# Ranks of the first group, the way of the graph output, and the places of the weight scales in a fused GNN and MoE kernel

**Profile.** One profiled execution on the slowest core, in us unless ns is written; L12 is line 12 of the kernel. 1 busy time (PEld: TensorE's weight loads), 2 busy tenths in 40 slices (PEclk: granted clock), 3 DMA queues, 4 the chain that ended last, 5 costly groups with the idle time before them and its releaser, 6 DMA issues.

```text
span 434.1 us, 11094 instructions
## 1 busy us (share of the span) xinstructions
PE 304.6 (70%) x3010; PEld 261.0 (60%) x3011; DVE 321.6 (74%) x759; ACT 291.4 (67%) x607; POOL 276.1 (64%) x302
## 2 busy tenths in 40 slices
PE   0564265999498405149699999999999999998000
PEld 0443143897295204038588888988988989887000
DVE  6666947806049669719838988988888889888897
ACT  2575294536920077039758999988989989999950
POOL 2015777777777788776766766766667667577400
PEclk9999999955766555559979999999999999999755
DMA  6899111111111111175574444444444444449996
GB/s 173 223 331 275 43 57 43 55 51 49 49 50 55 53 55 37 49 153 108 122 114 103 86 93 90 97 97 98 91 96 98 96 92 103 96 117 328 304 297 189
DMA packets 101954, 51.19 MB, mean 118 GB/s; under 512 B 64332, under 2 KB 96538, under 8 KB 101926
## 3 DMA queue, kind: packets, MB, share of 16 engines
q1 hardware_dynamic: 93286, 33.99, 32.8%
q0 software_dynamic: 8640, 16.87, 13.1%
HBM read 19.18 MB, written 23.14 MB: 98 GB/s over the span
## 4 chain that ended last, share of the span: by engine, by line
PE 42%; POOL 26%; issue 12%; DVE 8%; SPq 5%; DMA 4%; ACT 2%; ACTq 0%; DVEq 0%; POOLq 0%
POOL pool L532 26%; PE hidden L1314 20%; PE bank L1335 13%; PE bank L1332 7%; DVE res L1156 4%; SPq L450 2%; DMA pool<-rows,pos 2%; DMA shared<-pool 1%; DVE stats L875 1%; SPq L436 1%; DMA res<-in_x_dram 1%; PE bank L1220 1%; SPq L461 1%; ACT hidden L697 1%; SPq L430 1%
## 5 line engine op out<-in xcount | busy, mean ns | idle before, releaser
L582 POOL DMA_INDIRECT picked<-shared,kept x142 | 139.9, 985 | 60.2 <-issue 43.3
L532 POOL DMA_INDIRECT pool<-rows,pos x128 | 132.0, 1031 | 64.2 <-issue 37.2
L697 ACT ACTIVATE hidden<-hidden,b1T,scl 128x256 f32<-128x256 f32 x284 | 135.3, 537 | 23.6 <-PE hidden L1314 21.1
L1314 PE MATMUL hidden<-shared,w1p 128*128 128x256 f16 x852 | 112.3, 280 | 13.4 <-DMA shared<-pool 10.4
L1335 PE MATMUL bank<-w2p,shared 128*128 x1136 | 106.8, 220 | 0.0
L1332 PE MATMUL bank<-w2p,shared 128*128 x568 | 101.7, 221 | 2.3 <-DVE shared L1110 2.2
L1314 PEld LDWEIGHTS hidden<-shared,w1p 128*128 x852 | 79.8, 100 | 31.3 <-issue 20.7
L1110 DVE SCALAR_TENSOR_TENSOR shared<-hidden,scl,shared 128x1024 f16<-128x1024 f32 x71 | 91.1, 1284 | 7.4
L1335 PEld LDWEIGHTS bank<-w2p,shared 128*128 128x128 f16 x1136 | 88.6, 99 | 1.2
L1101 DVE TENSOR_SCALAR shared<-hidden,scl 128x512 f16<-128x512 f32 x71 | 53.2, 750 | 14.8 <-ACT hidden L697 9.6
L1220 PE MATMUL bank<-ident,xt 128*128 128x128 f32 x64 | 22.8, 460 | 58.1 <-ACT xt L624 58.1
(11 more groups left out here) (209 smaller groups left out, 331.7 us busy)
## 6 DMA issues: line engine op xcount, KB each, us to landing
res<-in_x_dram SPq DMA_DIRECT2D x8, 512.0 KB, 7.4
rows<-picked SPq DMA_DIRECT2D x8, 512.0 KB, 7.9
out_dram<-res SPq DMA_DIRECT2D x16, 256.0 KB, 4.0
picked<-shared,kept POOLq DMA_INDIRECT x142
w1f<-in_L_ffn_W_dram SPq DMA_DIRECT2D x1, 2048.0 KB, 10.8
w2f<-in_L_ffn_W_dram SPq DMA_DIRECT2D x4, 512.0 KB, 10.2
pool<-rows,pos POOLq DMA_INDIRECT x128, 2.3
w1f<-picked SPq DMA_DIRECT2D x4, 512.0 KB
```

The source lines that it names most:

```text
L532: po.indirect_dma_start(pool, bass.IndirectOffsetOnAxis(ap=pos[:, g, b, which:which + 1], axis=0), rows[:, g, b, :], None).then_inc(landed ...
L582: po.indirect_dma_start(picked, bass.IndirectOffsetOnAxis(ap=kept[:, n, a:a + 1], axis=0), ob[:, n, a, :], None, bounds_check=2 * N - 1, o ...
L697: ins = act.activation(hidden[k % 3][:, c * UNIT:(c + 1) * UNIT], hidden[k % 3][:, c * UNIT:(c + 1) * UNIT], ACT.Gelu, bias=b1T[:, bass.ds ...
L1314: mm = pe.matmul(o, w1p[:, bass.ds(w + (2 * c + wa) * P, P)], bT[:, k, xa, :], start=(m == 0), stop=(m == 2))
```

**Timings so far.**

| what | value |
|---|---|
| median of 3 runs | 434.95 us |
| the profiled execution, own time | 435.82 us |
| its span | 434.1 us |
| PE busy | 304.6 us (70%) |
| DVE busy | 321.6 us (74%) |
| ACT busy | 291.4 us (67%) |
| POOL busy | 276.1 us (64%) |
| chain that ended last | PE 42%, POOL 26%, issue 12%, DVE 8%, SPq 5%, DMA 4%, ACT 2% |
| largest line of that chain | POOL pool L532, 26% |

**Task.**

```python
# graph part: NODES = 25 tokens of each batch, 5 groups of nodes
norm_adj = dinv[:, :, None] * (adj + eye) * dinv[:, None, :]
h     = relu(norm_adj @ (xn @ W1[g]) + b1[g])          # 128 -> 256
out_g = relu(norm_adj @ (h @ W2[g]) + b2[g])           # 256 -> 128
fused[:, idx] += softmax(fusion_w)[g] * out_g
x = x + fused                                          # x[:, :25] only
# expert part: layernorm of the new x
logits = xt @ Wr + br; top-2 of 8; weights = top_p / top_p.sum()
h = gelu((xn * ln_g[e] + ln_b[e]) @ W1[e] + b1[e])     # 128 -> 512
y = h @ W2[e] + b2[e]
out = x + sum of weights * y over the two experts chosen
```

**Patch.** The ranks of the first group are taken in front of the second group's transposes, and VectorE's second part and places of that group stand in front of the statistics' sums of group 2. The graph output is no longer moved by eight transfers into a tile `gadd`; TensorE multiplies it with columns of the identity into PSUM (`gnn_down`), and VectorE adds it from there in four instructions. The maximum of the second weights is taken behind group 3. The maximum of the first weights, the scales and the first weights' remainder stand in front of `gnn_mix`, and on TensorE `weight_top` stands in front of `gnn_last`. The remainder of the second weights stays behind the last group's norms.

```diff
-            sp.wait_ge(gout_ready, 1)
-            for b in range(B):
-                p0 = SLOT * (b % BPH)
-                sp.dma_start(gadd[:, b, :], gout[p0:p0 + NODES, b // BPH, :]).then_inc(gadd_in, 16)
...
+        def hidden_pair(j):
+            return bank[j // 2][0:NODES, (j % 2) * 256:(j % 2) * 256 + HALF * D]
...
             def gnn_add():
-                ve.wait_ge(gadd_in, 16 * B)
+                ve.wait_ge(gadd_done, 1)
                 ve.wait_ge(x_in[LAST], 16)
-                after(ve.tensor_tensor(res[0:NODES, LAST], res[0:NODES, LAST], gadd[:, :, :], ALU.add))
+                for j in range(BPH):
+                    to = res[0:NODES, LAST, j:B:BPH]
+                    ins = ve.tensor_tensor(to, to, hidden_pair(j).rearrange("p (h d) -> p h d", h=HALF), ALU.add)
+                after(ins)
...
             def weight_maxima():
                 ve.wait_ge(folded, 1)
+                ve.tensor_reduce(wmax[:, 1:2], b1T[:, :], AX_X, ALU.max, apply_absolute_value=True)
+                tell(ve.tensor_reduce(wmax[:, 0:1], w1f[:, :], AX_X, ALU.max, apply_absolute_value=True), wmax_ready)
+
+            def second_maximum():
                 ve.wait_ge(w2_in, 16 * E // 2)
-                ve.tensor_reduce(wmax[:, 0:1], w1f[:, :], AX_X, ALU.max, apply_absolute_value=True)
-                ve.tensor_reduce(wmax[:, 1:2], b1T[:, :], AX_X, ALU.max, apply_absolute_value=True)
-                tell(ve.tensor_reduce(wmax[:, 2:3], w2f[:, :], AX_X, ALU.max, apply_absolute_value=True), wmax_ready)
+                after(ve.tensor_reduce(wmax[:, 2:3], w2f[:, :], AX_X, ALU.max, apply_absolute_value=True))
...
-            def weight_rest():
-                for i, (dst, src, s) in enumerate(((w1p, w1f, 0), (w2p, w2f, 3))):
+            def weight_rest(i):
+                dst, src, s = ((w1p, w1f, 0), (w2p, w2f, 3))[i]
...
+                if g == 0:
+                    second_part(g)
+                    places(g)
                 if g + 2 < LAST:
                     both_moments(g + 2)
-                second_part(g)
-                places(g)
+                if g > 0:
+                    second_part(g)
+                    places(g)
                 if g + 2 < LAST:
                     both_norms(g + 2)
...
                 if g == 3:
                     gnn_transposed()
+                    second_maximum()
...
                 if g == LAST - 1:
+                    weight_maxima()
                     gnn_support()
-                    weight_maxima()
-                    gnn_mix()
                     weight_top()
                     weight_scales()
+                    weight_rest(0)
+                    gnn_mix()
                     gnn_add()
                     all_stats(LAST)
                     both_moments(LAST)
                     both_norms(LAST)
-                    weight_rest()
+                    weight_rest(1)
...
+            def gnn_down():
+
+                pe.wait_ge(gout_ready, 1)
+                for j in range(BPH):
+                    mm = pe.matmul(hidden_pair(j), ident[:, SLOT * j:SLOT * j + NODES], gout[:, :, :], start=True, stop=True)
+                mm.then_inc(gadd_done, 1)
...
             for g in range(NS):
                 if g == LAST:
                     ranks(g - 1)
+                    pe.wait_ge(s2_ready, 3)
+                    weight_top()
                     gnn_last()
-                    weight_top()
+                    gnn_down()
+                if g == 1:
+                    ranks(g - 1)
                 turn_tokens(g, 0)
                 turn_tokens(g, 1)
-                if 0 < g < LAST:
+                if 1 < g < LAST:
                     ranks(g - 1)
```

More of the change, by code:

```diff
@@ L200, in build @@
         gb2r = sb("gb2r", [1, NG * D])
-        gadd = sb("gadd", [NODES, B, D])
         SHARED = 8716
@@ L253, in build @@
         b2_in = sem("b2_in")
-        gadd_in = sem("gadd_in")
+        gadd_done = sem("gadd_done")
         zeroed = sem("zeroed")
@@ L967, in weight_scales @@
                 tell(ve.scalar_tensor_tensor(scl[:, 4:5], pow2[:, 1:2], 2.0 ** -28, pow2[:, 2:3], ALU.mult, ALU.mult), scales_ready)
-            def weight_rest():
-                for i, (dst, src, s) in enumerate(((w1p, w1f, 0), (w2p, w2f, 3))):
[L971 to L977, removed]
+            def weight_rest(i):
+                dst, src, s = ((w1p, w1f, 0), (w2p, w2f, 3))[i]
+                ve.wait_ge(whi_ready, i + 1)
+                to = dst[:, :].rearrange("p (e n a d) -> p e n a d", e=E // 2, a=2, d=P)
+                of = src[:, :].rearrange("p (e n d) -> p e n d", e=E // 2, d=P)
+                for e in range(E // 2):
+                    ins = ve.scalar_tensor_tensor(to[:, e, :, 1, :], of[:, e], scl[:, s:s + 1], to[:, e, :, 0, :],
+                                                  ALU.mult, ALU.subtract)
+                ins.then_inc(weights_ready, 1)
             def fusion_max():
```

**Predicted.** GpSimd's rows and VectorE's table were taken to bound the first load, later units untouched. The table 2.0 to 3 us later against about 0.2 us of slack loses about 2.2 us: 437.1 us, range 433.0 to 440.0.

**After the run.** Slower: a run takes 0.82% more time than it did.

The changed kernel took 439.17 us (median of 12 runs, 436.58 to 442.34), the kernel before 435.75 us in the runs beside it (median of 12). The ratio is 1.0082, with a 95% interval of 1.0052 to 1.0113: about 3.6 us slower by this ratio. The forecast was 437.1 us, slower.

The account below looks back on a forecast made before the run.

Parts of the forecast that it names:

- Two chains release the first unit's load: Up to the first expert unit: GpSimd's rows land at 185.46 us, VectorE's table ends at 184.34 us; slack only a fraction of a microsecond.
- The first positions come about 4.7 us sooner: GpSimd's chain: first group's ranks no longer wait for the second group's transposes (3.02 us), so its positions come about 4.7 us sooner.
- Group 2's statistics are late by 2 us: VectorE's early groups: statistics start about 2 us late, root and normalisation wait, and about 2 us remain at 132 us.
- The second maximum is free: On VectorE: the second weights' maximum goes where VectorE waits for TensorE, and costs nothing.
- The graph's last matmuls start 8 us later and take 13 us: On TensorE, behind the 4.41 us maximum and scales: start about 8 us later, take about 13 us, end near 153 us.
- Mix and sum 3 us, products 3 us, additions 1.5 us, statistics 5 us, logits 7.6 us: Steps after the graph's last matmuls, from near 153 us: these lengths put the logits' end at 173 to 174 us.
- The table is 2 to 3 us later, and 2.2 us are lost: At VectorE's unit table: 2.0 to 3 us later against about 0.2 us of slack, so about 2.2 us lost.
- Strongest way to the other side: TensorE at full clock through the graph's matmuls, 2 us delay absorbed: both chains end earlier, about 432.5 us; faster given 0.22.

**Why the prediction was right, and which of its terms were mis-sized.**

The main cause of the slowdown is the place of the weight maximum and scales in front of the graph's last matmuls. VectorE's maximum of 4.41 us and the exchange with TensorE now come before matmuls on which the graph output, the last group's statistics, its logits and the unit table all wait. That new order by itself, on the kernel before, took 1.013 times as long (1.0036 to 1.0224, about 5.6 us). With it alone put back, the whole change took 1.0002 times the kernel before (0.9958 to 1.0046) in place of 1.0082. The traces agree. From VectorE's places of the group before the last to the end of the unit table the kernel before took 54.9 us, with the new order alone 60.5 us, with the whole change 57.2 us, and with the whole change but the old order 53.5 us.

A second, smaller cause is VectorE's half of the early part, where the first group's second part and places stand in front of group 2's moments. Both halves alone cost a ratio of 1.0042 (1.0014 to 1.007); TensorE's half alone gave 0.9971 (0.9933 to 1.0008). The move of the graph output by TensorE is a gain: with the transfers back, the changed kernel took 1.0166 (1.0072 to 1.026) and VectorE waited 7.16 us for the graph output in place of 3.76 us. It gives back over half of what the order costs. On the old order the same move shortened the way to the table by only 1.4 us (54.9 to 53.5 us), since VectorE's weight remainders then held the last routing.

Point by point:

- *Two chains release the first unit's load, GpSimd's rows and VectorE's table, with almost no slack between them.* This held in the profiled execution of the kernel before. With the early part alone GpSimd started 4.7 us sooner, and the kernel got no faster. In the changed kernel GpSimd had sent its head rows by 179 us, while the load waited for the table until 188.23 us. The slack differs between executions, though. Three kernels that leave VectorE's early list as it was reached the places of the group before the last at 127.6 to 128.0 us, where the kernel before had 129.45 us as two stretches of TensorE work ran longer in its trace. In an execution with short stretches its table would have had an estimated 1.5 us of slack (129.45 less 127.9 to 128.0 us); no such execution of it was traced.
- *The first positions come about 4.7 us sooner.* GpSimd started at 25.42 us in place of 30.17 us: held.
- *Group 2's statistics are late by 2 us, and the groups behind inherit it.* It held until 98 us: the places of group 4 came at 99.02 us in place of 97.04. By 130 us only 0.3 us remained in the profiled execution, as two stretches of TensorE work ran shorter there (6.48 us in place of 7.61, 6.98 in place of 7.54). Where these stretches ran alike, 1.8 us remained at that point: 131.22 against 129.45 us with the transfers put back, where they were long, and 129.75 against 127.97 us with the early part put back, where they were short. The ratio of 1.0042 over ten runs agrees with a delay of nearly 2 us that mostly stays.
- *The second maximum is free.* It starts no wait of its own: VectorE's wait for TensorE ahead of group 4's places shrank from 10.17 us to 5.76 us. Its place was not tried by itself.
- *The graph's last matmuls start 8 us later and take 13 us.* The start held, given the 0.3 us: 138.46 against 132.11 us is 6.35 us, made of the maximum and about 1.6 us of exchange for the scales, and with a full 2 us it would be 8. The length was mis-sized. It was 14.5 us, as all of it ran at the lower clock (granted clock 0.50, 0.72 us a pair). In the kernel before, the first five pairs ran at the higher one (granted clock 1.00, 0.42 us a pair). In both traces the clock fell between 134.0 and 134.5 us, in the kernel before with TensorE busy since 132.11 us, in the changed kernel with TensorE idle. So the later start put the matmuls behind the fall; that the longer idle time caused it is not shown. The prediction carried over a length from rows that the change moved to another level of the clock.
- *Mix and sum 3 us, products 3 us, additions 1.5 us, statistics 5 us, logits 7.6 us.* Measured 3.0, 3.76, 1.4, 4.8 and 7.6 us, with the logits' end at 173.56 us where 173 to 174 us were forecast. The products had no counterpart in the trace of the kernel before, and took 0.8 us more than the 3 us forecast. The end of the logits fits partly by luck: the smaller inherited delay (1.7 us less) made up for the 1.5 us by which the graph's matmuls were longer.
- *The table is 2 to 3 us later, and 2.2 us are lost.* The trace shows 2.6 us at both table and load. The measured 3.6 us is larger than the forecast of 2.2 us. The trace had a small inherited delay (0.3 us); with the full 2 us and matmuls of 14.5 us the sum would have been near 4 us. So the loss was forecast too small mainly by the 1.5 us of the matmuls.
- *Strongest way to the other side: full clock in the graph's matmuls, early delay absorbed.* The delay mostly did not show in the profiled execution, but the clock went the other way (0.50 through all of the graph's matmuls), and neither chain could bring the load forward.

The page of the Trainium skill "TensorE: Matmul & The Clock Gate", section "HAM oscillation — how this bites in real kernels", says that a long enough wait between bursts of matmuls returns TensorE to the half clock. The changed kernel's trace agrees with it: after the idle 7.31 us every pair of the graph's matmuls took 0.72 us. The trace of the kernel before shows a fall without such a wait, after 2.76 us of idle time and about 2 us of these matmuls.

The page "DMA: Bandwidth & Descriptors" of the Trainium skill, section "Anatomy of one DMA — SWDGE (gpsimd) path", puts about 2.0 us of fixed time on one transfer that GpSimd issues, most of it completion. The eight transfers here are issued from SyncE, so the figure is no price for them. In the kernel before their issues began from 148.0 to 153.2 us and took 0.66 to 0.87 us each, and the addition began at 155.45 us, 2.2 us behind the start of the last. The row of issues, at 5.2 us, was the larger part.

**What to carry to other kernels.**

When two chains meet at one point, shortening one buys no more than the time by which it ends after the other; before work is moved, measure both ends. Work that "has to be done anyway" should stand behind whatever the longest chain waits for, and a stage moved ahead of other engines' work must be charged with the time by which it makes them start later, and with the level of the clock that their matmuls then meet. A move that makes one output early (here the first positions) can delay the input of a loop that runs through three engines, and such a loop passes its delay on from group to group.

**What the runs showed of the hardware.**

The clock record does not always follow TensorE's pace. The view of stretches for one execution of the kernel before with the early part alone (stretch, its length, busy us of PE, PEld, DVE, ACT and POOL with counts, granted clock, DMA share, GB/s) shows a clock of 1.00:

```profile
90.00:92.00 2.00, 2.00 (x11) 2.00 (x11) 0.00 (x0) 0.82 (x3) 1.70 (x2) 1.00 0.25 74
```

while the kernel before did the same fp32 products at nearly twice the pace with a clock of 1.00, and at the same pace with a clock of 0.50:

```profile
84.00:86.00 2.00, 2.00 (x21) 2.00 (x20) 1.76 (x11) 0.36 (x2) 1.52 (x4) 1.00 0.10 33
...
90.00:92.00 2.00, 2.00 (x11) 2.00 (x11) 0.00 (x0) 0.00 (x0) 1.39 (x3) 0.50 0.10 33
```

Both executions did 11 matmuls in the 2 us from 90 us on, and the kernel before 21 in the 2 us from 84 us on. The 64 products of that stage took 13.65 us in the execution with the early part and 11.07 us in the kernel before, and the groups behind them were later by 5 us, of which 2 us was there before the stage. What sets this pace was not tried. The lesson for reading is that lengths of single instructions are the safer sign of TensorE's pace.
